# A graph network layer and a mixture of experts on one core: TensorE's order of turns, products and sums between the two graphs

**Profiler page.** How to read it: one execution, slowest core, us unless ns; L and a number is a source line. 1 busy time by engine, 2 the same in 40 slices (tenths; PEclk the granted TensorE clock), 3 DMA queues, 4 the chain that set the end, 5 groups by cost and what they waited for, 6 DMA issues and landing times.

```text
span 2281.5 us, 36390 instructions
## 1 busy us (share of the span) xinstructions
PE 1873.3 (82%) x10392; PEld 1205.6 (53%) x10392; DVE 1733.4 (76%) x4980; ACT 881.3 (39%) x2255; POOL 1551.2 (68%) x1715
## 2 busy tenths in 40 slices
PE   5677876688898888888667779999998999899818
PEld 3444444455555555555445556665555655555517
DVE  7689998899999999999669835656555655556567
ACT  4521111244444344444136534444443443434315
POOL 0557777777777777777765557777777777777710
PEclk9889997799999999999888769999998999999969
DMA  6434444444444444444640013333223232233279
GB/s 197 139 103 121 126 123 132 124 127 126 127 131 126 126 130 128 124 132 125 175 141 3 8 37 78 74 82 81 71 70 87 69 69 70 61 73 74 64 254 325
DMA packets 154492, 252.84 MB, mean 111 GB/s; under 512 B 39974, under 2 KB 79828, under 8 KB 154292
## 3 DMA queue, kind: packets, MB, share of 16 engines
q0 software_dynamic: 58624, 116.81, 22.0%
q1 hardware_dynamic: 95668, 133.66, 18.6%
HBM read 210.21 MB, written 40.15 MB: 110 GB/s over the span
## 4 chain that ended last, share of the span: by engine, by line
PE 34%; DVE 25%; issue 15%; POOL 15%; DMA 6%; DVEq 1%; ACT 1%; SPq 0%; ACTq 0%; POOLq 0%
PE pb L1329 10%; PE pb L1343 10%; POOL Gb L752 6%; DVE x_sb L2470 5%; PE pb L1420 5%; DMA Gb<-table,idx 4%; POOL tab L710 3%; DVE Gb L1640 3%; POOL early L752 2%; PE pb L1316 2%; POOL early L710 2%; DVE big L1604 2%; PE pb L1130 2%; DVE x_sb L1863 2%; DMA early<-table,idx 1%
## 5 line engine op out<-in xcount | busy, mean ns | idle before, releaser
L752 POOL DMA_INDIRECT Gb<-table,idx x528 | 544.0, 1030 | 198.0 <-issue 135.6
L1343 PE MATMUL pb<-Gb,early 128*128 128x256 f32 x1568 | 397.8, 398 | 45.8 <-DVE idx L2539 45.6
L1329 PE MATMUL pb<-big,Gb 128*128 128x512 f32 (+1 forms) x832 | 415.6, 615 | 10.2 <-DVE acc L1764 9.6
L1316 PE MATMUL pb<-x_sb 128*128 128x394 bf16 x1024 | 299.2, 337 | 81.2 <-DVE x_sb L2470 77.5
L1420 PE MATMUL pb<-Gb,Sall 128*128 128x264 f32 x1056 | 332.4, 418 | 37.8 <-DVE Gb L1640 37.8
L1343 PEld LDWEIGHTS pb<-Gb,early 128*128 128x128 f32 x1568 | 289.9, 194 | 134.0 <-DVE idx L2539 60.4
L2470 DVE TENSOR_SCALAR x_sb<-iota,x_sb 128x394 bf16<-128x394 f16 x1024 | 344.9, 385 | 0.0
L752 POOL DMA_INDIRECT early<-table,idx x256 | 265.3, 1036 | 78.0 <-issue 65.8
L829 ACT ACTIVATE early<-pb,b1c 128x512 f32<-128x512 f32 (+1 forms) x208 | 137.7, 663 | 400.4 <-PE pb L1329 400.1
L710 POOL DMA_INDIRECT dl<-table,idx x224 | 220.8, 986 | 87.4 <-issue 64.0
L710 POOL DMA_INDIRECT tab<-table,idx x224 | 220.1, 982 | 68.2 <-issue 63.4
(11 more groups left out here) (446 smaller groups left out, 3171.8 us busy)
## 6 DMA issues: line engine op xcount, KB each, us to landing
Sall<-dlT SPq DMA_DIRECT2D x180, 256.0 KB
Y<-idx SPq DMA_DIRECT2D x96, 256.0 KB
x_sb<-in_x_dram SPq DMA_DIRECT2D x8, 1536.0 KB, 14.4
big<-Y SPq DMA_DIRECT2D x12, 1024.0 KB, 9.3
Gb<-table,idx POOLq DMA_INDIRECT x528
early<-table,idx POOLq DMA_INDIRECT x464
out_dram<-x_sb SPq DMA_DIRECT2D x24, 256.0 KB
Gb<-in_L_ffn_W_dram SPq DMA_DIRECT2D x8, 512.0 KB, 7.0
```

The source lines that it names most:

```text
L752: g.indirect_dma_start(out=G1[i % 3][:, k, :], out_offset=None, in_=g1.table, in_offset=bass.IndirectOffsetOnAxis(ap=g1.idx[:, c:c + 1], a ...
L1316: pe.matmul(pbank[5 + 2 * w][:, 0:HW], A, Bv[n], start=j % HB == 0, stop=j % HB == HB - 1).then_inc(p_pl, 1)
L1329: t = pe.matmul(pbank[b][:, 0:nt * 128], W1s[:, w, k, f * 128:f * 128 + 128], xT[:, t0:t0 + nt, k * 128:k * 128 + 128], start=k == 0, stop ...
L1343: t = pe.matmul(pbank[b][:, 0:D], hh[:, bi % 2, f, j * 128:j * 128 + 128], W2s[:, w, f, :], start=f == 0, stop=f == 3)
```

**Starting point.**

| | before |
|---|---|
| time, median of 3 | 2281.59 us (2281.37 to 2283.75) |
| time of the profiled execution | 2283.27 us |
| its span | 2281.5 us |
| TensorE matmul busy | 1873.3 us, 82% |
| VectorE busy | 1733.4 us, 76% |
| GpSimd busy | 1551.2 us, 68% |
| ScalarE busy | 881.3 us, 39% |

**Task.**

```python
# end of the first graph layer, x is the kernel's input
out = out.reshape(N, H * C) + bias
out = out + x_normalised
out = jax.nn.elu(out)
mu = jnp.mean(out, axis=-1, keepdims=True)
var = jnp.var(out, axis=-1, keepdims=True)
y = (out - mu) * jax.lax.rsqrt(var + LN_EPS) * ln_scale + ln_bias
x = x + y
# start of the second layer
x3 = _layernorm(x)
h = x3 @ W_gat            # 16 columns, and from it the attention terms
```

**Modification.** In each row of the schedule, TensorE's list has A first and then, before the change, the sums B, the turns tr and the products ft. After it the order is A, tr, ft, B. The lists of the other engines and all instructions stay as they are; the values that semaphores are waited for follow the new places in the list.

```diff
                 ao += [("f1", i) for i in ft] + [("xt", i) for i in xt]
-                po += [("B", i) for i in bt] + [("tr", i) for i in ft] + [("ft", i) for i in xt]
+                po += [("tr", i) for i in ft] + [("ft", i) for i in xt] + [("B", i) for i in bt]
                 for n, g in [x for x in late if x[0] == k]:
```

**After the run.** Change in run time: +0.6%.

| | before | after |
|---|---|---|
| time, median | 2281.56 us | 2295.34 us |
| lowest and highest | 2276.47 to 2283.75 us | 2290.30 to 2298.37 us |
| ratio after to before | | 1.006 (95%: 1.0049 to 1.0072) |
| time of the profiled execution | 2283.27 us | 2293.72 us |
| its span | 2281.5 us | 2291.9 us |

The kernel became slower by 0.6%, about 13.8 us. The work is the same: in the two pages TensorE is busy for 1873.3 and 1872.5 us, VectorE for 1733.4 and 1729.5 us.

The account below looks back on a forecast made before the run. VectorE, busy about nine tenths before 1294 us, sets the time between the graphs. Four groups' net waits add 11 us, 8.5 after GpSimd relief; the end gains about 1.4: +7 us, 2288.5 us, range 2283.5 to 2293.5.

Parts of the forecast that it names:

- The likeliest direction: Whole kernel: slower, given a chance of 0.75, against 0.14 for within 0.2% and 0.11 for faster.
- The place of the stall: Between the graphs, first turn of each of four groups: TensorE's wait for f1, behind GpSimd, now stands ahead of B.
- the net wait for B: VectorE between the graphs: longer wait less absorbed old waits, 2.8 us for each of four groups, 11 us.
- The stall: At a group's first turn: l1 can start at about 1242.45 in place of 1238.20, 4.2 us later.
- New waits behind the stall: VectorE's waits for B in rows after a group's first turn: the prediction's sum had no term for them.
- The absorption: VectorE's old waits for B, 5.6 us over nine, about 1.4 us a group: mostly absorbed by the longer wait.
- The relief by GpSimd: VectorE would idle while GpSimd normalises, where two operations had taken 1.60 us: some 0.7 us a group taken off.
- The gain at the end: Fifth group: tr may start before the last B, so the tail of turns and products ends about 1.4 us sooner.
- The way to the other side: Stalls near 1 us a group, tail at full clock after starting sooner: about 2276 us; chance of faster 0.11.

**Why the direction was right and the size half of what came.**

The time was forecast at 2288.5 us with a range of 2283.5 to 2293.5 us, slower by 7 us. It is 2295.34 us, slower by 13.8 us. The likeliest direction came, the size was out of the range.

The main cause: VectorE sets the pace between the graphs and needs two sums B from TensorE in each row. TensorE's first turn of a group of tiles must wait for GpSimd's scale and shift. The change puts that wait ahead of the B's that VectorE needs next. VectorE's waits for B rose from 5.6 to 23.2 us, and 20.4 us of the 23.2 are four stalls of 4.5 us with a second one of 0.6 us behind each. With the changed order in these four rows alone the kernel was 12.6 us slower and the stage between the graphs 12.2 us longer, of 13.5 with the whole change. With the changed order everywhere but the turns two rows later, when GpSimd's values are there, the wait fell to 3.9 us and the time to 2283.14 us, level with the kernel before; that is still 7.5 us above the old order with the same delay, and the delay also leaves fewer B's behind turns. That TensorE doesn't take a ready B ahead of a turn that waits is what the traces show in every group; the Trainium skill, "PSUM — Partial Sum Buffer", section "Engine vs sequencer instructions", states the rule: matmuls start and complete in program order. The trace agrees: TensorE's matmuls had been idle for 3.72 us when the turn began at 1244.64, and the B, whose inputs were ready, came behind it.

- **The place of the stall** was read rightly: four groups, the first turn, the wait for GpSimd. The fifth group lies where VectorE's rows are nearly over and made no stall (0.30 us, as before).
- **The failed step is the net wait for B**, put at 4.2 us of stall less 1.4 us of absorbed old waits, 2.8 us a group and 11 us in all. It measured 17.6 us. Two terms of it were too small.
- **The stall, put at 4.2 us a group (16.8 us in all), measured 5.1 us (20.4 us).** The prediction counted one B behind the turn where VectorE needs two, and took the B at 1237.73 in the kernel before for the one that VectorE used at 1238.20. After the change the second B comes 1.06 us behind the first and an l1 takes 0.48 us, so VectorE waits 0.6 us again. The first wait was 0.3 us longer than forecast as well: the turn took 1.18 us in place of 0.93. The lines of the kernel before show that the B at 1237.73 was the second of the pair:

```profile
1236.66 1.06 PE L1457 MATMUL pb<-x_sb,ident 128*128 128x256 f32 x2
...
1237.73 1.06 PE L1457 MATMUL pb<-x_sb,ident 128*128 128x256 f32 x2
...
1239.04 0.48 DVE L1722 SCALAR_TENSOR_TENSOR x_sb<-big,rs,pb 128x256 f32<-128x256 f32 x1 [0.37 <-PE pb L1458]
```

- **New waits behind the stall had been put at nothing and measured 2.5 us.** The absorption itself held: of the 5.6 us that VectorE waited for B before, 5.3 are gone in the kernel with the changed order in the four rows alone. But with the whole change new ones came in the rows behind the stall (0.60; 0.36; 0.62 and 0.59; 0.34 us), where B stands behind turns that wait for ScalarE's copies: TensorE's waits for these copies rose from 1.2 us (once) to 8.8 us (11 times). That such rows cost by themselves was shown with B kept first in the first two rows of each group: no stall of 4.5 us, and still 5.3 us slower, with 11.9 us of waits for B. Together, 20.4 - 5.3 + 2.5 = 17.6 us.
- **The relief by GpSimd** was put at 2.8 us for all groups and was about right: VectorE's l0 operations were busy for 25.0 us before and 22.8 us after, the elu operations for 21.6 and 20.8 us, 3.0 us together. Where they ran beside GpSimd's division a pair of l0 took 1.59 us, else 0.87 us, and three such pairs of the kernel before lie outside the division after the change.
- **The gain at the end** was forecast at 1.4 us; from VectorE's last l1 to the end of the stage it was 2.8 us, which made the miss smaller. The second turn of the fifth group started 2.1 us earlier against VectorE's last l1, and the way from there to the end was 0.7 us shorter: two of its rows of turns and products took 2.00 us each at the higher clock, where the kernel before took 2.46 us at a granted clock of 0.50 (1.2 GHz). With the changed order only in the last row that has a B the end gained the same 2.8 us.
- **The way to the other side** (stalls near 1 us because TensorE catches up, and a tail at the full clock) came true only in a part of its tail. TensorE didn't catch up: the turn started only when ScalarE's data came, and both B's followed it at once, at 1245.62 and 1246.68.

The sum with the measured terms: +17.6 us of waits for B, -3.0 us of faster VectorE operations, -2.8 us at the end make +11.8 us of the stage's 13.5 us. The other 1.7 us are spread over small gaps and were not traced to one thing. Also left open is how the clock would have moved with the order but without the stalls: no run separates the two.

A first guess of the experiments fell as well: that only the row of the first turn counts. With B ahead of the turns in just those four rows, and behind them in all others, the kernel was 18.6 us slower than the kernel before, no better than with the whole change. TensorE left its wait at the same point and had then an A, two turns that waited for ScalarE and the products to do before the next B; VectorE waited 4.56 us there, one row later.

**What to carry to other kernels.**

In an in-order list, an operation that waits for a slow chain (here GpSimd's roots) delays all that stands behind it, so put behind it only what nobody on the critical engine needs before the wait ends, and count the rows behind it too: the next operation that the critical engine needs must not have a second wait in front of it. Look first whether the waiting operation can be scheduled later: two rows of delay brought the changed order back to the time of the kernel before (2283.14 us), and the old order with the same delay measured 2275.63 us, 0.26% less than the kernel before, of which 1.9 us lie in the stage. When a stall is sized, count every operation that the critical engine needs behind it (here two B's, not one), and ask what stands ahead of the next one when the engine comes out of the stall.

**What the runs showed of the hardware.**

TensorE's clock had a small part in the stall, and less than the duration of the B's suggests. Windows around the first stall and around the same rows before (us; busy time and instructions of TensorE's matmuls and weight loads, VectorE, ScalarE, GpSimd; granted clock; DMA share; GB/s), after:

```profile
1206.00:1223.00 17.00, 9.77 (x30) 5.56 (x30) 10.81 (x36) 9.77 (x24) 12.67 (x40) 0.60 0.00 0
```

and before:

```profile
1206.00:1219.00 13.00, 7.42 (x24) 3.69 (x21) 11.48 (x41) 5.93 (x15) 8.50 (x33) 0.74 0.00 0
```

The granted clock averages 0.60 in place of 0.74, but the first window is 4 us longer and holds other work as well. Instruction by instruction the picture is this. The B's that VectorE waited for took 1.06 us each (granted clock 0.50 from 1244.6 to 1248.0), but the same B's had taken 1.06 us in the kernel before, too, in three of the four groups (0.52 from 1236.6 to 1238.8), and 0.67 and 0.92 us in the third. Where the granted clock is 1.00 a B takes 0.60 us (1205.64 in the kernel before). The first turn of a group took 0.93 us in three of the four groups before (granted clock 1.00 from 1240.4 to 1241.4) and 1.18 us in all four after. So what the clock added to a stall, against the kernel before, is 0.25 us of the turn in three groups, and some tenths of a microsecond of the B's in the third.

The second thing is that VectorE's l0 and elu operations took up to twice as long beside GpSimd's division (1.59 us for a pair of l0, 0.87 us else; 0.53 to 0.82 us for an elu operation, 0.39 us else), while u, with one operand in PSUM, kept its 0.41 us in the same rows. Timeline of VectorE in the kernel before, while GpSimd divides from 1218.55 to 1223.73:

```profile
1219.21 0.81 DVE L1683 SCALAR_TENSOR_TENSOR big<-early 128x256 f32<-128x256 f32 x1
1219.94 1.59 DVE L1718 SCALAR_TENSOR_TENSOR big<-big,mv,early 128x256 f32<-128x256 f32 x2
1221.45 0.41 DVE L1679 TENSOR_TENSOR big<-big,pb 128x256 f32<-128x256 f32 x1
```

The Trainium skill, "GPSIMD Engine Reference", section "Specifications", says that GpSimd shares its SBUF interfaces with VectorE and contends with VectorE instructions that have two SBUF inputs. The trace agrees with both sides of it: l0 and the elu operation have two such inputs, u has one.
